# Transposes moved from TensorE to DMA, and the output projection's ternary weights moved into the K/V/Q projection stage

### Which function is being tuned?

```python
xn = layernorm(x)                              # x: (2, 8192, 2048)
# attention: 16 query heads, 4 K/V heads, head size 128, causal
qkv = ternary_linear(xn, w_qkv)                # w_qkv: (3072, 2048)
q, k = rope(rms_norm(q)) * q_gain, rope(rms_norm(k))
y = softmax(causal(q k^T / sqrt(128))) v
s = ternary_linear(rms_norm(y), w_proj)        # w_proj: (2048, 2048)
# feed-forward: int8 weights, 2048 -> 8192 -> 2048
f = ((silu(xn w_gate * s_gate) * (xn w_up * s_up)) w_down) * s_down
out = x + s * silu(f)

def ternary_linear(x, w):     # groups of 128 along a row of w, bf16
    scale = mean(abs(w), group); q = clip(round(w / scale), -1, 1)
    return x @ (q * scale).T
```

### What does the change do?

The first stage transposes only its first four tiles on TensorE; all others are stored as they are, and each is transposed when it is loaded, one DMA for a tile. K and Q are transposed by one DMA for each unit, from SBUF to SBUF, in place of four TensorE transposes and a DVE copy. The 64 blocks of w_proj are made in the second stage, one after every third unit, with their loads and stores on POOL's queue. The second stage's matmuls rotate over seven PSUM banks in place of six. The rotation table is halved, and the squares go to a bf16 tile.

```diff
-QP = [(0, c, b) for b in (4, 5, 0, 1, 2, 3) for c in range(16)] + [(1, c, b) for c in range(16) for b in range(4)]
+QP = [(c, b) for b in (4, 5, 0, 1, 2, 3) for c in range(16)]
-Q_AT = {4 + (7 * q) // 6: q for q in range(NQP)}
+Q_AT = {4 + (15 * q) // 8: q for q in range(NQP)}
+XO1_AT = {28 + 4 * j: j for j in range(4)}
+XA0_AT = {130 + 4 * j: j for j in range(4)}
+PP = [(c, b) for c in range(16) for b in range(4)]
...
 # first stage, SyncE
             def x_store(n):
-                sync.wait_ge(s_lev, 2 * n + 2)
...
+                sync.wait_ge(s_norm, n + 1)
+                sync.dma_start(E["scr_X"][LN[n][0]], xn[n % 4][:]).then_inc(s_xn[n % 4], 16)
...
+                    sync.dma_start_transpose(xo[1][:, j], E["scr_X"][4 * (4 + j)]).then_inc(s_ot, 16)
...
+                    sync.dma_start_transpose(xo[0][:, j], E["scr_X"][j]).then_inc(s_xa, 16)
...
 # first stage, TensorE
             def background(k):
-                if k - 2 in LN_AT:
-                    ln_tr(LN_AT[k - 2], 0)
-                if k - 3 in LN_AT:
-                    ln_tr(LN_AT[k - 3], 1)
                 if k in Q_AT:
                     q_sum(Q_AT[k])
...
 # second stage, SyncE
+            def x_tile(i, j):
+                if i >= 2 and j == 0:
+                    sync.wait_ge(s_un, 12 * (i - 1))
+                sync.dma_start_transpose(xa[i % 2][:, j], E["scr_X"][4 * i + j]).then_inc(s_xa[i % 2], 16)
...
+            def turned(e):
+
+                kind, i, p = units[roped[e]]
+                sync.wait_ge(s_ro, e + 1)
+                if p == 0 and i >= 2:
+                    sync.wait_ge((s_kst if kind == "K" else s_qst)[i % 2], 16 * (i // 2))
+                dst = kst[i % 2][:, :, 128 * p:128 * (p + 1)] if kind == "K" else \
+                    qst[i % 2][:, p, :].rearrange("p (h q) -> p h q", h=4)
+                sync.dma_start_transpose(dst, ro[e % 4][:].rearrange("p h d -> p (h d)")).then_inc(s_te[e % 4], 16)
...
             for i in range(16):
+                turned(8 * i)
+                if i >= 1:
+
+                    sync.wait_ge(s_te[0], 16 * (2 * i + 1))
+                    for j in range(1, 4):
+                        sync.wait_ge(s_te[j], 16 * 2 * i)
+                    sync.dma_start(E["scr_Q"][:, :, i - 1, :].rearrange("g p x -> p g x"),
+                                   qst[(i - 1) % 2][:]).then_inc(s_qst[(i - 1) % 2], 16)
+                for j in range(4):
+                    if j > 0:
+                        turned(8 * i + j)
+                    if 2 <= i + 1 < 16:
+                        x_tile(i + 1, j)
+                if 2 <= i + 1 < 16:
+                    rope_load(i + 1)
                 sync.wait_ge(s_vc, 4 * (i + 1))
...
+                turned(8 * i + 4)
+                sync.wait_ge(s_te[0], 16 * (2 * i + 2))
+                for j in range(1, 4):
+                    sync.wait_ge(s_te[j], 16 * (2 * i + 1))
                 sync.dma_start(E["scr_K"][:, :, 512 * i:512 * (i + 1)].rearrange("g p k -> p g k"),
                                kst[i % 2][:]).then_inc(s_kst[i % 2], 16)
...
+                for e in range(8 * i + 5, 8 * i + 8):
+                    turned(e)
...
 # second stage, TensorE
                 for c in range(16):
-                    ins = t_.matmul(bank(n % 6), xa[i % 2][:, tile, c, :], wq[blk_w][:, c, :], start=(c == 0), stop=(c == 15))
+                    ins = t_.matmul(bank(n % 7), xa[i % 2][:, tile, c, :], wq[blk_w][:, c, :], start=(c == 0), stop=(c == 15))
                 ins.then_inc(s_un, 1)
-                if n >= 3 and n - 3 in e_of:
-                    tr(e_of[n - 3])
...
+                if n % 3 == 2:
+                    q = NQP + n // 3
+                    t_.wait_ge(s_ab, q + 1)
+                    t_.wait_ge(s_sc, q)
+                    t_.matmul(qs, E["oneb"][:], ab[q % 2][:], start=True, stop=True).then_inc(s_qs, 1)
...
 # second stage, ACT
             for n, (kind, i, p) in enumerate(units):
+                if n % 3 == 1:
+                    p_sign(NQP + n // 3)
...
 # second stage, DVE
                 if e >= 4:
-                    v.wait_ge(s_tr, e - 3)
+                    v.wait_ge(s_te[e % 4], 16 * (e // 4))
...
+            def p_tern(q):
+                v.wait_ge(s_qs, q + 1)
+                v.tensor_scalar(scb[:], qs, 1.0 / 128.0, BF16_1EM8, ALU.mult, ALU.max).then_inc(s_sc, 1)
+                if q >= NQP + 2:
+                    v.wait_ge(s_ps[q % 2], 16 * ((q - NQP) // 2))
+                w = wt[q % 2][:]
+                v.drain()
+                v.scalar_tensor_tensor(w, scb[:], 257.0 / 512.0, ab[q % 2][:], ALU.mult, ALU.is_lt)
+                v.drain()
+                v.tensor_tensor(w, w, scb[:], ALU.mult)
+                v.wait_ge(s_sgn, q + 1)
+                v.drain()
+                v.tensor_tensor(w, w, sgn[q % 2][:], ALU.mult).then_inc(s_wt, 1)
+
+            for n in range(len(units)):
+                if n in e_of:
+                    rope(e_of[n])
+                if n % 3 == 2:
+                    p_tern(NQP + n // 3)
```

More of the change, by code:

```diff
@@ L153, in _phase_f @@
     xin = [xt[0][:], xt[1][:], xpro[:, 0:2048], xpro[:, 2048:4096]]
-    xn = [fsb(f"f_xn{i}", [128, D], BF16) for i in range(2)]
-    xs = [fsb(f"f_xs{i}", [128, 16, 128], BF16) for i in range(2)]
+    xn = [fsb(f"f_xn{i}", [128, D], BF16) for i in range(4)]
     bst = fsb("f_bst", [128, 4, 6], F32)
@@ L177, in _phase_f @@
     s_lt, s_lev = sem("f_s_lt"), sem("f_s_lev")
-    s_xs = [sem("f_s_xs0"), sem("f_s_xs1")]
-    s_xst = sem("f_s_xst")
+    s_xn = [sem(f"f_s_xn{i}") for i in range(4)]
+    s_ot = sem("f_s_ot")
     s_w = [sem(f"f_s_w{i}") for i in range(NR)]
@@ L188, in _phase_f @@
     s_xa, s_wq = sem("a_s_xa0"), [sem(f"a_s_wq{i}") for i in range(6)]
[L189 to L196, removed]
+    E.update(f_xn=s_xn, f_ws=s_ws, f_dst=s_dst, s_xa0=s_xa, s_wq=s_wq, s_q=(s_wb, s_ab, s_sgn, s_qs, s_sc, s_wt))
     with nc.Block() as blk:
@@ L259, in _ @@
                     x_load(LN_AT[k + 3])
-                if k - 5 in LN_AT:
-                    n = LN_AT[k - 5]
+                if k - 3 in LN_AT:
+                    n = LN_AT[k - 3]
                     x_store(n)
-                    if not ln_own(n):
-                        n_xs[OTHER_NO[n] % 2] += 1
+                    n_xn[n % 4] += 1
                 if k - 2 in Q_AT:
@@ L268, in _ @@
                     n_ws[q % 2] += 1
+                if k in XO1_AT:
+                    j = XO1_AT[k]
+                    if j == 0:
+                        for par in range(4):
+                            sync.wait_ge(s_xn[par], 16 * n_xn[par])
+                    sync.dma_start_transpose(xo[1][:, j], E["scr_X"][4 * (4 + j)]).then_inc(s_ot, 16)
+                if k in XA0_AT:
+                    j = XA0_AT[k]
+                    if j == 0:
+                        for par in range(4):
+                            sync.wait_ge(s_xn[par], 16 * n_xn[par])
+                        sync.wait_ge(s_wf, 128)
+                    sync.dma_start_transpose(xo[0][:, j], E["scr_X"][j]).then_inc(s_xa, 16)
                 if k == 120:
-                    sync.wait_ge(s_xst, 16 * 8)
                     for par in range(2):
-                        sync.wait_ge(s_xs[par], 16 * n_xs[par])
                         sync.wait_ge(s_ws[par], 16 * n_ws[par])
-                    sync.wait_ge(s_wf, 128)
-                    sync.dma_start(E["h0"][:].rearrange("p (t f) -> p t f", t=4),
-                                   E["scr_X"][0:4].rearrange("t p f -> p t f")).then_inc(s_xa, 16)
                     sync.dma_start(E["h2"][:].rearrange("p (c o) -> p c o", c=16),
@@ L352, in _ @@
                 x = xo[t]
-                t_.wait_ge(s_lev, 8 * (t + 1))
+                if t == 0:
+                    t_.wait_ge(s_lev, 8)
+                else:
+                    t_.wait_ge(s_ot, 64)
                 for o in range(64):
@@ L397, in ln_ev @@
                 s.wait_ge(s_lt, grp + 1)
-                if half == 0 and not ln_own(n) and OTHER_NO[n] >= 2:
-                    s.wait_ge(s_xs[OTHER_NO[n] % 2], 16 * (OTHER_NO[n] // 2))
-                s.activation(ln_dst(n)[:, 8 * half:8 * half + 8, :],
+                s.activation(xo[0][:, n, 8 * half:8 * half + 8, :],
                              tp(grp).rearrange("p (c t) -> p c t", t=128), AF.Copy).then_inc(s_lev, 1)
@@ L530, in _phase_a @@
     xa = [E["h0"][:].rearrange("p (t c k) -> p t c k", t=4, c=16), asb("a_xa1", [128, 4, 16, 128], BF16)[:]]
-    rp = [asb(f"a_rp{i}", [128, 4, 256], F32) for i in range(2)]
-    sqs = asb("a_sqs", [128, 4, 128], F32)
+    rp = [asb(f"a_rp{i}", [128, 4, 128], F32) for i in range(2)]
+    sqs = asb("a_sqs", [128, 4, 128], BF16)
     ssq = [asb(f"a_ssq{i}", [128, 4], F32) for i in range(2)]
@@ L542, in _phase_a @@
     qst = [asb(f"a_qst{i}", [128, 4, 512], BF16) for i in range(2)]
+    wb = [asb(f"a_wb{i}", [128, 512], BF16) for i in range(2)]
+    ab = [asb(f"a_ab{i}", [128, 512], BF16) for i in range(2)]
```

(101 more changed lines are left out.)

88 lines of the change are left out of this document (34 added, 54 removed).

### What did one profiled run look like?

One profiled execution on the slowest core, in us unless ns is written; L12 is line 12 of the kernel. 1 busy time (PEld: TensorE's weight loads), 2 busy tenths in 40 slices (PEclk: granted clock), 3 DMA queues, 4 the chain that ended last, 5 costly groups with the idle time before them and its releaser, 6 DMA issues.

```text
span 4796.2 us, 72018 instructions; the slowest of 8 cores (4777.8 to 4796.2 us)
## 1 busy us (share of the span) xinstructions
PE 4672.2 (97%) x22568; PEld 2140.9 (45%) x22568; DVE 2961.2 (62%) x3926; ACT 2474.2 (52%) x3829; POOL 500.8 (10%) x938
## 2 busy tenths in 40 slices
PE   8999999999999999999999999999999999999999
PEld 4444444444444444444444444444444434444444
DVE  4555444555434565556767877778777777777355
ACT  3444434444322333336777777555677777765211
POOL 2222222122210000000000000000000000000100
PEclk9999999999999999999999999999999999999999
DMA  8788998888975222224222323333222232223686
GB/s 276 231 251 251 243 262 258 260 249 250 254 213 178 102 102 102 84 80 159 92 93 97 105 90 114 109 107 120 97 93 97 93 102 82 86 94 104 212 262 217
DMA packets 333208, 751.59 MB, mean 157 GB/s; under 512 B 93216, under 2 KB 187680, under 8 KB 320032
## 3 DMA queue, kind: packets, MB, share of 16 engines
q0 software_dynamic: 133632, 423.68, 28.5%
q1 hardware_dynamic: 199200, 323.22, 21.3%
HBM read 444.81 MB, written 121.63 MB: 118 GB/s over the span
## 4 chain that ended last, share of the span: by engine, by line
PE 45%; ACT 4%; issue 2%; DVEq 1%; DVE 1%; DMA 1%; ACTq 0%; POOLq 0%
PE ps L833 14%; PE ps L971 9%; PE ps L842 8%; PE ps L986 8%; PE ps L1331 5%; ACT b_p L1025 2%; DVEq L1046 1%; ACT L857 1%; ACT b_sil L856 1%; DMA wre<-wdn 1%; ACT L852 0%; DVE b_acc L1050 0%; ACTq L1016 0%; PE ps L993 0%; DVEq L1058 0%
## 5 line engine op out<-in xcount | busy, mean ns | idle before, releaser
L1050 DVE TENSOR_TENSOR b_acc<-b_acc,b_p 128x1024 f32<-128x1024 f32 x960 | 1176.2, 1225 | 493.2 <-ACT b_p L1025 436.1
L1025 ACT ACTIVATE b_p<-ps 128x1024 bf16<-128x1024 f32 x1088 | 1099.9, 1022 | 645.2 <-PE ps L971 547.2
L365 PE MATMUL ps<-h,f_wr 128*128 128x512 bf16 x4096 | 903.6, 379 | 1.6 <-ACT h L400 1.6
L971 PE MATMUL ps<-h 128*128 128x512 bf16 x2176 | 648.2, 379 | 41.9 <-ACT b_p L1025 28.4
L986 PE MATMUL ps<-b_p,h 128*128 128x512 bf16 x2176 | 648.9, 380 | 11.0 <-DVE b_yst L892 9.6
L365 PEld LDWEIGHTS ps<-h,f_wr 128*128 128x128 bf16 x4096 | 399.9, 98 | 473.3 <-issue 1.8
L833 PE MATMUL ps<-xo,b_wr 128*128 128x512 bf16 x2336 | 584.1, 380 | 4.5 <-DVE fus L866 4.5
L381 PE MATMUL ps<-fus,f_wr 128*128 128x512 bf16 x2048 | 454.0, 380 | 0.0
L833 PE MATMUL ps<-xo,wre 128*128 128x512 bf16 x1760 | 440.8, 381 | 5.0 <-issue 2.9
L833 PEld LDWEIGHTS ps<-xo,b_wr 128*128 128x128 bf16 x2336 | 228.8, 98 | 283.1 <-issue 10.0
L971 PEld LDWEIGHTS ps<-h 128*128 128x128 bf16 x2176 | 204.9, 98 | 327.7 <-issue 100.9
(11 more groups left out here) (107 smaller groups left out, 5010.1 us busy)
## 6 DMA issues: line engine op xcount, KB each, us to landing
f_wr<-wgu POOLq DMA_DIRECT2D x256, 512.0 KB, 6.7
b_wr<-wgu POOLq DMA_DIRECT2D x146, 512.0 KB, 3.6
f_wr<-wdn POOLq DMA_DIRECT2D x128, 512.0 KB, 6.6
f_xt<-xb SPq DMA_DIRECT2D x62, 1024.0 KB, 7.5
wre<-wgu POOLq DMA_DIRECT2D x110, 512.0 KB, 3.7
b_wr<-wdn POOLq DMA_DIRECT2D x73, 512.0 KB, 3.6
scr_X<-f_xs SPq DMA_DIRECT2D x56, 512.0 KB, 6.1
wre<-wdn POOLq DMA_DIRECT2D x55, 512.0 KB, 3.6
```

The costliest lines, as they stand in the source:

```text
L365: ins = t_.matmul(bank(b0 + half), wr[u % NR][:, c], x[:, :, c, :], start=(c == 0), stop=(c == 15))
L971: ins = t_.matmul(spair[n % 2][:, 512 * i:512 * (i + 1)], kb[:, 128 * kt:128 * (kt + 1)], qb[:, m, :], start=True, stop=True)
L1025: s.activation(prb[:, a % NP].rearrange("p i h q -> p (i h q)"), spair[n % 2], AF.Exp).then_inc(s_act, 1)
L1050: v.tensor_tensor(acc[:], acc[:], flat(a), ALU.add).then_inc(s_add, 1)
```

### How fast was the old version?

| what | value |
|---|---|
| median of the runs | 4798.49 us |
| the profiled execution, its own time | 4797.76 us |
| its span, slowest of the 8 cores | 4796.2 us (4777.8 to 4796.2) |
| TensorE busy (PE) | 4672.2 us, 97% |
| DVE busy | 2961.2 us, 62% |
| ACT busy | 2474.2 us, 52% |
| POOL busy | 500.8 us, 10% |
| DMA, the queue of POOL | 423.68 MB, 28.5% of 16 engines |
| DMA, the queue of SyncE | 323.22 MB, 21.3% |

### What was predicted before the run?

The prediction took TensorE to bound the kernel where the change acts: 75 us and 50 us of transposes leave its stream, 125 us in sum, giving 4673; about 12 us for hand-overs make 4685 us, range 4655 to 5000.

### Did it help?

Change in run time: -1.6%.

The changed kernel takes 4721.64 and 4724.72 us, against 4796.36 to 4800.45 us before: a ratio of 0.9843, 95% interval [0.9815, 0.9872]. That is 76 us less; 113 were forecast.

The account below looks back on a forecast made before the run.

Parts of the forecast that it names:

- TensorE bounds both stages: From 30 to 700 us TensorE is busy 669 of 670 us, in the K/V/Q projection 200 of 200.
- The background transposes are 75 us: First stage: 960 transposes leave TensorE's stream at 79 ns each, which saves 75 us.
- The transposes of K and Q are 50 us: Projection stage: 512 transposes of K and Q leave TensorE at 97 ns each, which saves 50 us.
- The 64 sums only move and bring nothing: Column sums for the output projection's weights, 0.38 us each, move between two TensorE-bound stages and save nothing.
- About 12 us are lost at the borders, because the last queries have to be turned by a DMA: Both borders of the projection stage: longer hand-overs add about 12 us, since a DMA turns the last queries before storing.
- DVE does not take over: Projection stage: the vector engine's work per chunk rises from 25.4 to some 34 us, 81%, so it stays below TensorE.
- The stream of transposing DMAs holds its 75 GB/s: Projection stage: 3.1 MB per chunk on a single queue needs about 75 GB/s; no row prices it, the open point.
- The way to a slower kernel: Transposing DMAs below about 60 GB/s: chunks over 50 us; at 48 GB/s 66 us, ending near 5000 us; slower 0.37.

### Why was the prediction right or wrong?

The main cause of the faster kernel: TensorE bounds the first stage, and the change takes 960 transposes out of its stream there. Put back alone, into a bank that nobody reads, in a version of the changed kernel with plain copies for the transposing DMAs, they cost 52 us (4767.95 against 4715.4 us), with ACT's and DVE's work and TensorE's idle time unchanged. The rest of the first stage's 81 us are 64 column sums of w_proj (14 us) and some 14 us of waits for w_proj's loads with the lowered clock after the longest, on the core that sets the time. In the second stage the gain of 512 transposes (28 us) was used up by the 64 sums that moved there (14 us) and by new waits at its start (12 us with the lowered clock).

Point by point:

- *TensorE bounds both stages.* Right before and after: on cores whose traces lack no records it is busy 670 of 670 us and 300 of 300 us in the changed kernel.
- *The background transposes are 75 us.* The mechanism was right, the size wrong: 52 us measured. This is the step of the working that failed. The prediction took busy time divided by count, 79 ns, but the next instruction starts some 0.17 us before the busy time of a group ends. From the start of eight transposes to the start of what follows, the timeline of the kernel before shows 0.44 us, 55 ns each.
- *The transposes of K and Q are 50 us.* Mis-sized for the same reason: 55 ns each are 28 us, and with them put back on TensorE the kernel with plain copies took 22 us more (its second stage 24 us more on average over the cores).
- *The 64 sums only move and bring nothing.* Nearly right in sum, wrong in the parts. A sum moves the stream by 0.22 us, not 0.38. Moving the blocks takes 14 us of sums and up to 14 us of waits from the first stage, and puts into the second 14 us of sums, new waits at its start and 5 us at its end. With the blocks back in the first stage the kernel with plain copies took 2 to 9 us more, but the mean span of its eight cores was 2 us shorter: the move brings only what it takes from the slowest core's waits.
- *About 12 us are lost at the borders, because the last queries have to be turned by a DMA.* Too low by 6 us, and the reason wrong. The start of the second stage waits 10 us more than before (16.2 against 6.1), two of its waits at column sums, and loses 2 us more to the lower clock. Plain DMAs in place of the transposing ones bring these waits down to 10.1 us, and with the w_proj blocks back in the first stage as well they are 2.2 us, so of the 16 us on the slowest core some 6 belong to the transposing DMAs and some 8 to the blocks. The hand-over to the third stage grew from 9.5 to 15.5 us, stayed at 15.4 with Q transposed on TensorE, and fell to 10.0 when the w_proj blocks left the stage. In the changed kernel POOL issues the last block's store at 2088.6 us and the third stage begins at 2094.6; the profile shows 5.3 us of POOL's time between them as issue, and what it spends them on stays open.
- *DVE does not take over.* Right: TensorE did not wait in the steady chunks. DVE's share there is 0.73, against 0.81 forecast. The forecast counted 5.3 ternary units in a chunk, but 64 blocks in 16 chunks are 4; with 4 its own sum gives 31 us and 0.74.
- *The stream of transposing DMAs holds its 75 GB/s.* Right. The DMA share rose from 0.29 to 0.85, and with plain copies in their place the second stage was 7 us shorter on the slowest core (5 on average over the cores), all of it at the start. The way to a slower kernel, transposing DMAs below 60 GB/s, was not taken. Its price was also too low: chunks of 66 us in place of 41.9 would make 16 times 24 us, which ends near 5070 us, outside the range, and not near 5000.

In sum: 125 us less 12 were forecast. By start-to-start prices the two groups of transposes are 53 and 28 us, 81 in all; the stage borders cost 12 and 6 us, the vanished waits of the first stage gave back some 14, and the third stage took 1 us more. That is 76, which was measured. The forecast of 4685 us lay 37 us below the measured time: the price of a transpose made its gain 44 us too large, the borders cost 6 us more than it allowed and the third stage 1, and the vanished waits, which it did not see, gave 14 back. That the error was not larger is in part luck, since those 14 us were not in its working; and the range, 4655 to 5000 us, was wide enough to hold the measured time although a third of the forecast gain did not come.

### What carries over to other kernels?

Price an instruction on a pipelined engine by what it moves its successor, read from a timeline from start to start, and never by busy time over count: for short groups the second was off by 1.4 to 1.8 here. Work that leaves a bounding engine's stream is worth its full price only in the steady part; at the borders of a stage the waits are for loads and last stores, and they swallowed it here: 12 of 14 us. Background work moved from one bounded stage to another costs the same there, plus a wait at each end where its first inputs come late and its last output is waited for. And read the order of a DMA queue at the start of a stage: here the first small transfer that frees a buffer was issued only after 55 us of larger ones, and DVE and TensorE waited for it.

### What did the runs show of the hardware?

- Transposing DMAs land later than plain ones of the same bytes, and are dearer for what carries them. A 512 KB tile landed in 6.7 us against 5.3, a 128 KB turn of K in 3.8 against 2.9, one of Q in 3.3 against 2.0; the DMA share of the steady second stage was 0.85 against 0.58 at 150 and 149 GB/s. The Trainium skill, page "Advanced Engine Details and Errata", section "X-Bar Transpose (TRN2)", says that they are as fast as regular DMAs; here they took 1.3 to 1.65 times as long to land, and the share of the engines was half as much again.
- SyncE itself is held by them. In the timeline of its queue (changed kernel, steady part) a tile takes 2.6 to 4.5 us to issue (14.2 us for the four of a chunk, of its 42.3) and a turn of K 1.2 us, where plain copies in the same places took 0.45 to 1.58 and 0.6 to 0.9 us:

```profile
start us, us, engine line op out<-in xcount [idle before <-releaser]
...
1714.36 3.19 SPq L572 DMA_TRANSPOSE h<-scr_X  x1
1717.65 1.23 SPq L600 DMA_TRANSPOSE a_kst<-a_ro  x1
1718.92 4.46 SPq L572 DMA_TRANSPOSE h<-scr_X  x1
...
1724.75 2.55 SPq L572 DMA_TRANSPOSE h<-scr_X  x1
```

- A long wait of TensorE can cost more than itself. After 5.16 us of idle time in the first stage of the kernel with plain copies and the w_proj blocks back in that stage, 32 matmuls took 8.72 us where they take 7.07 elsewhere, and the granted clock averages 0.53 from 1247.7 to 1251.2 us: most of that stretch ran at 1.2 in place of 2.4 GHz. After the eight waits of at most 1.02 us in the same stage the matmuls took their usual time.
